# Decoder layer on one core: attention as one chain of 17 slots per batch across batches

**Profiler page.** How to read it: one execution, slowest core, us unless ns; L and a number is a source line. 1 busy time by engine, 2 the same in 40 slices (tenths; PEclk the granted TensorE clock), 3 DMA queues, 4 the chain that set the end, 5 groups by cost and what they waited for, 6 DMA issues and landing times.

```text
span 1937.6 us, 27034 instructions
## 1 busy us (share of the span) xinstructions
PE 1863.5 (96%) x8320; PEld 1163.1 (60%) x8320; DVE 1245.3 (64%) x2511; ACT 795.5 (41%) x1499; POOL 328.2 (17%) x310
## 2 busy tenths in 40 slices
PE   6999989998999989888999999999999999999999
PEld 4667656766676657555555555555555555555555
DVE  5778877787878867676755555555555555555543
ACT  3777557773777556564322222222222222222221
POOL 2322222222222212221110111101101110111100
PEclk9999999999999999999999999999999999999999
DMA  7767457663676367873111211112111211121102
GB/s 179 159 143 143 88 121 145 143 135 71 145 148 143 88 128 142 133 131 75 49 49 49 58 44 50 50 51 60 38 49 49 65 35 49 50 61 39 50 19 87
DMA packets 436258, 170.06 MB, mean 88 GB/s; under 512 B 358120, under 2 KB 411112, under 8 KB 436200
## 3 DMA queue, kind: packets, MB, share of 16 engines
q1 hardware_dynamic: 436200, 169.42, 39.1%
HBM read 79.44 MB, written 4.98 MB: 44 GB/s over the span
## 4 chain that ended last, share of the span: by engine, by line
PE 52%; DVE 0%; issue 0%; ACT 0%
PE bank L190 17%; PE bank L192 17%; PE bank L191 17%; PE bank L390 0%; DVE x L1517 0%; DVE act_buf L1502 0%; DVE inter_lo L1510 0%; ACT inter_hi L1455 0%
## 5 line engine op out<-in xcount | busy, mean ns | idle before, releaser
L1445 ACT ACTIVATE act_buf<-bank,row_now 128x512 f32<-128x512 f32 x128 | 87.9, 687 | 477.0 <-PE bank L192 477.0
L1127 DVE SCALAR_TENSOR_TENSOR prob<-prob,rinv 128x512 f16<-128x512 f32 x272 | 236.4, 869 | 64.7 <-ACT prob L961 63.8
L961 ACT ACTIVATE prob<-prob,rinv 128x512 f16<-128x512 f32 x272 | 196.1, 721 | 132.6 <-DMA turned<-prob 66.1
L362 POOL TENSOR_TENSOR dq_w<-dq_turned,scale_cols 128x512 f32<-128x512 f16 x90 | 105.7, 1175 | 828.3 <-DMA dq_turned<-dq_codes 787.0
L951 ACT ACTIVATE prob<-bank,neg_max 128x512 f32<-128x512 f32 x272 | 186.0, 684 | 96.2 <-DVE neg_max L1133 90.3
L190 PE MATMUL bank<-wd_hi,inter_hi 128*128 128x512 f32 x512 | 224.6, 439 | 0.8 <-DVE x L1517 0.8
L1502 DVE SCALAR_TENSOR_TENSOR act_buf<-bank,row_now,act_buf 128x512 f32<-128x512 f32 x128 | 95.9, 750 | 189.7 <-PE bank L192 189.7
L1455 ACT ACTIVATE inter_hi<-act_buf 128x512 fp32r<-128x512 f32 x128 | 80.9, 632 | 303.6 <-DVE act_buf L1502 303.6
L1133 DVE TENSOR_REDUCE neg_max<-bank 128x1 f32<-128x512 f32 x272 | 186.4, 685 | 23.9 <-PE bank L192 20.5
L192 PE MATMUL bank<-wd_hi,inter_lo 128*128 128x512 f32 x512 | 200.3, 391 | 0.0
L191 PE MATMUL bank<-wd_lo,inter_hi 128*128 128x512 f32 x512 | 198.9, 389 | 0.0
(11 more groups left out here) (158 smaller groups left out, 3413.0 us busy)
## 6 DMA issues: line engine op xcount, KB each, us to landing
scale_cols<-scales_T SPq DMA_DIRECT2D x96, 256.0 KB
wq_st<-in_L_attn_Wq_dram SPq DMA_DIRECT2D x64, 256.0 KB, 3.1
wo_st<-in_L_attn_Wo_dram SPq DMA_DIRECT2D x64, 256.0 KB, 3.0
turned<-prob SPq DMA_TRANSPOSE x272, 3.1
x<-in_x_dram SPq DMA_DIRECT2D x4, 1024.0 KB, 9.7
packed<-L_ffn_gate_W_packed_dram SPq DMA_DIRECT2D x16, 256.0 KB, 2.9
packed<-n_L_ffn_up_W_packed_dram SPq DMA_DIRECT2D x16, 256.0 KB, 3.0
packed<-L_ffn_down_W_packed_dram SPq DMA_DIRECT2D x16, 256.0 KB, 4.1
```

Of the source, the lines that this page charges most:

```text
L362: ins = pool.tensor_tensor(dq[2][n % 2], dq[1][n % 2], scale_cols[:, n % 3, :], ALU.mult)
L961: act.activation(prob16[:, j % 2, 0, :], prob[:, j % 2, :], ACT.Copy, scale=rinv14[:, p, j:j + 1]).then_inc(p_hi16_made, 1)
L1127: dve.scalar_tensor_tensor(out=prob16[:, j % 2, 1, :], in0=prob[:, j % 2, :], scalar=rinv14[:, p, j:j + 1], in1=prob16[:, j % 2, 0, :], op ...
L1445: act.activation(act_buf[n][:], product_banks(g, b, n)[0][:], ACT.Gelu_apprx_tanh, scale=row_now[:, gp, n, 0:1]).then_inc(gelu_made, 1)
```

**Starting point.**

| what | value |
|---|---|
| time, median of 3 runs | 1941.86 us (1937.66 to 1942.22) |
| profiled execution | 1939.4 us, span 1937.6 us |
| PE busy | 1863.5 us, 96% of the span |
| DVE busy | 1245.3 us, 64% |
| ACT busy | 795.5 us, 41% |
| POOL busy | 328.2 us, 17% |
| first transpose of the second normalisation (L875) | 235.8 us from the start |
| last transpose of the second normalisation | 903.1 us from the start |

**Computes.**

```python
# x: (4, 512, 512) float32, ctx: (4, 512, 256) float32
x = x + attn(layernorm(x))             # 16 heads of 128; one shared key and value (multi-query)
x = x + xattn(layernorm(x), ctx)       # see below
x = x + ffn(layernorm(x))              # 4096 wide, weights of 4-bit codes with scales

def attn(h):
    q = (h @ Wq + bq).reshape(B, S, 16, 128); k = h @ Wk + bk; v = h @ Wv + bv
    p = softmax(einsum('bnhd,bmd->bnhm', q, k) / sqrt(128))
    return einsum('bnhm,bmd->bnhd', p, v).reshape(B, S, 2048) @ Wo + bo

def xattn(h, ctx):                     # ctx -> query, key -> 512 x 512 softmax; h @ softmax
    query = ctx @ xWq.T + xbq; key = ctx @ xWk.T + xbk
    return einsum('bln,bmn->blm', h, softmax(einsum('bnd,bmd->bnm', query, key)))

def ffn(h):
    return (gelu_tanh(h @ Wg.T) * (h @ Wu.T)) @ Wd.T
```

**Patch.** The batches' pipelines are joined into one chain. A batch is 17 slots. Slot s of batch b holds the queries of head s; work that lags by 1, 2, 3 or 4 slots belongs to the previous batch in the first slots (`owner`), and the weights of the next batch's heads are fetched ahead (`ahead`). `first_heads` and the iterations 17 to 19 of a batch are gone, but for the last batch. The transposes of the first normalisation of batch b+1 stand in slot 16, keys and values in slots 0 and 1, the context's transposes and products in slots 1 and 2. The sum x + attention and the statistics of the second normalisation stand in slots 3 and 4 of the next batch; it is scaled in slot 5, split into two float16 parts in slot 6, and turned by DMA instead of PE. The cross product of batch b-1 is one tile per slot in slots 8 to 11 and uses the bank `ps_pv`. The third normalisation's statistics follow in slots 9 to 12. The projection's first pass starts its sum by itself, and the matmuls of zeros are gone. The last batch's second normalisation and cross product stay as they were. At the start, x comes in four tiles with a semaphore each, other loads have semaphores of their own and another order; the later batches' x comes a tile per slot; the scales are turned in batch 0 instead of the last batch. The loops over heads are written out; a loop over batches 1 and 2 is left.

```diff
-    LN1, CTX, KEY, VALT, XQ, XK = 0, 4, 6, 7, 8, 9
+    LN1, KEY, VALT, CTX, XQ, XK = 0, 4, 5, 6, 8, 9
...
-    LOOP0, LOOP1 = 4, H - 2
+    SEAM = 14
+    CROSS_AT, L2_SPLIT, L3_AT = 8, 6, 9
...
+            def owner(b, s, lag, heads, first):
+                h = s - lag
+                if h >= 0:
+                    return (b, h) if h < heads else None
+                h += H + 1
+                return (b - 1, h) if h < heads and not first else None
...
-            ITEM_AT = {(H, 2): 0, (H, 3): 1, (H + 1, 2): 2, (H + 1, 3): 3, (H + 2, 0): CTX, (H + 2, 1): CTX + 1,
-                       (H + 2, 2): KEY}
-            ITEMS_AFTER = (VALT, XQ, XK)
-            ITEM_BANK = [ps_q] * 4 + [ps_s[0], ps_s[1], ps_q, ps_q, ps_s[0], ps_s[1]]
+            ITEM_AT = {(0, 0): KEY, (1, 0): VALT, (1, 3): CTX, (2, 0): CTX + 1, (2, 1): XQ, (2, 2): XK}
+            EVICT_AT = {(0, 1): KEY, (1, 1): VALT, (2, 0): CTX, (2, 1): CTX + 1, (2, 2): XQ, (2, 3): XK}
+            ITEM_BANK = [ps_q] * 6 + [ps_pv] * 4
...
+            def batches(engine, slot):
+                for s in range(SEAM):
+                    slot(0, s, True, False)
+                with engine.Fori(0, B - 2) as b:
+                    for s in range(SEAM, H + 1):
+                        slot(b, s, False, False)
+                    for s in range(SEAM):
+                        slot(b + 1, s, False, False)
+                for s in range(SEAM, H + 1):
+                    slot(B - 2, s, False, False)
+                for s in range(LAST + 1):
+                    slot(B - 1, s, False, True)
...
+                def turn_second_layernorm(b, t):
+                    sp.wait_ge(l2_lo, START + b * NT + t + 1)
+                    if t == 0:
+                        sp.wait_ge(xm_mm, START + b * NT)
+                    sp.dma_start_transpose(l2T[:, t], l2_rows[:, t % 2].rearrange("p a n -> p (a n)"))\
+                      .then_inc(l2_turned[t % 2], 16)
...
     (PE)
+                def slot(b, s, first, last):
+                    out_head, pv_head = owner(b, s, 4, H, first), owner(b, s, 3, H, first)
                     for j in range(NT):
+                        if j == 0 and out_head:
+                            project(*out_head, 0)
+                        if j < 2 and pv_head:
+                            if j == 0 and not first and CROSS_AT < s <= CROSS_AT + NT:
+                                pe.wait_ge(xm_added, START + (b - 1) * NT + s - CROSS_AT)
+                            attend(*pv_head, j)
+                        if j >= 2 and s < H:
+                            queries(b, s, HALVES[j - 2])
...
+                        if owner(b, s, 1, H + 1, first):
+                            scores(*owner(b, s, 1, H + 1, first), j)
+                        if j > 0 and out_head:
+                            project(*out_head, j)
+                        if item_at(b, s, j, last):
...
+                            item(*item_at(b, s, j, last), ITEM_BANK[n])
+                        if j == 2 and not first and CROSS_AT <= s < CROSS_AT + NT:
+                            pe.wait_ge(at_lo_made, START + b * H + s - 2)
+                            cross_product(b - 1, s - CROSS_AT, ps_pv, False)
...
-                        for t in range(NT):
-                            pe.matmul(acc[t][:], zeros[:, 0:P], zeros[:], start=True, stop=False,
-                                      skip_group_check=True)
...
     (DVE, in slot)
+                        if s == 3 and j < 2 and not first:
+                            if j == 0:
+                                dve.wait_ge(bo_added, (b - 1) * NT + NT)
+                            add_attention(b - 1, 2 * j)
+                            add_attention(b - 1, 2 * j + 1)
+                        if s == 3 and j >= 2 and not first:
+                            dve.wait_ge(att_added, (b - 1) * NT + NT)
+                            hold(dve)
+                            layer_norm_stats(dve, stats_index(b - 1, 2), x_tile(b - 1), (2 * j - 4, 2 * j - 3))
+                        if s == 4 and j == 0 and not first:
+                            layer_norm_aggregate(dve, stats_index(b - 1, 2))
+                        if s == L2_SPLIT - 1 and not first:
+                            layer_norm_tile(stats_index(b - 1, 2), j, x_tile(b - 1))
+                        if s == L2_SPLIT and not first:
+                            second_layernorm_lo(b - 1, j)
```

More of the change, by code:

```diff
@@ L102, in decoder_layer @@
         scales_T = nc.dram_tensor("scales_T", (3, P * 512), F32, kind="Internal").ap()
-        x_loaded = [sem("x_first_loaded"), sem("x_rest_loaded")]
+        x_first_loaded = [sem(f"x_first_loaded{t}") for t in range(NT)]
+        x_rest_loaded = sem("x_rest_loaded")
+        kv_loaded = sem("kv_loaded")
+        xw_loaded = sem("xw_loaded")
+        bo_loaded = sem("bo_loaded")
         small_loaded = sem("small_loaded")
@@ L135, in decoder_layer @@
         l2_lo = sem("l2_lo")
+        l2_turned = [sem(f"l2_turned{n}") for n in range(2)]
         l3_mm = sem("l3_mm")
@@ L507, in turned_probabilities, with cross_probabilities, l3_at @@
                 return turned16[:, p, :, c, :], turned16[:, p, :, NT + c, :]
[L509 to L519, removed]
+            def cross_probabilities(c, last):
+                if last:
+                    return turned_probabilities(XH % 2, c)
+                return turned_cross[:, :, c, :], turned_cross[:, :, NT + c, :]
+            def l3_at(s, j):
+                return {(H, 2): 0, (H, 3): 1, (H + 1, 2): 2, (H + 1, 3): 3}.get((s, j))
             def split_count(b, n):
                 return START + b * SPLITS + (n + 1 if n < VALT else n)
[L525 to L540, removed]
+            def batches(engine, slot):
[10 more added lines that the diff above has]
+                    slot(B - 1, s, False, True)
             scales_raw = [packed[:, n, :].bitcast(F32) for n in range(3)]
@@ L547, in _ @@
             def _(sp):
[L548 to L567, removed]
@@ L585, in iteration @@
[L585 to L610, removed]
@@ L612, in _ @@
[L612 to L620, removed]
+                        turned = turned_cross[:, j]
+                    else:
+                        sp.wait_ge(pv_mm, prior(b, H, h))
+                        turned = turned16[:, h % 2, j]
@@ L622, in keep_scales, with load_scales @@
+                def load_scales():
+                    with nc.allow_non_contiguous_dma(reason="scales"):
+                        for n, src in enumerate((gate_s_in, up_s_in, down_s_in)):
+                            sp.dma_start(scales_raw[n].rearrange("p (n k) -> p n k", k=src.shape[1]),
+                                         src.rearrange("(n p) k -> p n k", p=P)).then_inc(scales_loaded, 16)
                 def keep_scales():
@@ new lines, in _ @@
+                for t in range(NT):
+                    load_x(0, t, x_first_loaded[t])
+                sp.dma_start(wkv[:, 0], wk_in.rearrange("(c p) d -> p c d", p=P)).then_inc(kv_loaded, 16)
+                sp.dma_start(wkv[:, 1], wv_in.rearrange("(c p) d -> p c d", p=P)).then_inc(kv_loaded, 16)
+                load_wq(0, 0)
+                with nc.allow_non_contiguous_dma(reason="biases as columns, once"):
+                    for dst, src in (
+                        (bk[:], bk_in.rearrange("(p a) -> p a", a=1)),
+                        (bv[:], bv_in.rearrange("(p a) -> p a", a=1)),
+                        (xbq[:], xbq_in.rearrange("(p a) -> p a", a=1)),
+                        (xbk[:], xbk_in.rearrange("(p a) -> p a", a=1)),
+                    ):
+                        sp.dma_start(dst, src).then_inc(small_loaded, 16)
+                    for n in range(2):
+                        half = slice(n * H // 2, (n + 1) * H // 2)
+                        sp.dma_start(bq[:, half], bq_in.rearrange("(h d) -> d h", d=HD)[:, half])\
+                          .then_inc(small_loaded, 16)
@@ L649, in _ @@
+                load_wq(0, 1)
+                sp.dma_start(xw[:, 0, :], xwq_in).then_inc(xw_loaded, 16)
+                sp.dma_start(xw[:, 1, :], xwk_in).then_inc(xw_loaded, 16)
+                sp.dma_start(ctx_sb[:], ctx_dram[0]).then_inc(ctx_loaded, 16)
+                sp.dma_start(bo[:], bo_in.partition_broadcast(P)).then_inc(bo_loaded, 16)
+                load_scales()
                 for b in range(B):
-                    batch(b, b < B - 1)
+                    for s in range(LAST + 1 if b == B - 1 else H + 1):
+                        slot(b, s, b == 0, b == B - 1)
@@ new lines, in prepare_scales @@
+                def prepare_scales():
+                    pool.wait_ge(scales_loaded, 48)
+                    pool.wait_ge(rows_prepared, 4)
+                    for n in range(2):
+                        raw = scales_raw[n].rearrange("p (n k) -> p k n", k=D // BLK)
+                        cols = scale_cols[:, n, :].rearrange("p (k n) -> p k n", k=D // BLK)
```

(195 more changed lines are left out.)

652 lines of the change are left out of this document (239 added, 413 removed).

**Estimate beforehand.** PE was taken to bound the kernel within a batch. Savings at seams, transposes, zeros, last batch and start made 52 us; less 10 us coming back, 42 us less: 1899 us, range 1878 to 1923.

**After the run.** The edit cost 1.1% of the run time.

The changed kernel takes 1960.53 us (median of 4 runs, 1958.72 to 1965.32); the kernel before takes 1939.76 us beside it (median of 4). The ratio is 1.0112 with a 95% interval of 1.0086 to 1.0137: it is slower by 1.1%. 1899 us was predicted, and slower had a chance of 0.07.

A forecast was written before the change was run, and what follows sets the result against it.

The forecast's parts named there:

- keeps PE supplied at the seams: At the three seams between batches, the joined chain was to keep PE supplied and save 27 us in all.
- strongest way to slower: Softmax chain falls behind PE in the fuller slots: 1.2 us lost in each of 51 slots, 61 us, ending near 1961 us.
- 9 us lost at each seam: At each of three seams between batches PE was said to lose 9 us, 27 in all, which the chain saves.
- thin windows: Profile stretches with missing matmuls: 38 missing, 8 us, near 470 us; 24 missing, 5 us, near 710 us.
- 3 us for transposes and zeros: Second normalisation's transposes leave PE for three batches, saving 6 us; sixteen matmuls of zeros go, saving 4 us.
- give-back: Time coming back because slots 3, 5, 6, 13 and 16 give DVE more work: 10 us for three batches.
- 3 us per batch for slot 3: Slot 3 gives DVE 5.5 us of sums and statistics with 2.4 us spare, so PE waits about 3 us.
- the stretch near 710 us: Read as a seam between batches: one stretch lacks 24 matmuls, 5 us, at a granted clock of 0.66.
- 5 were predicted for the start: At the kernel's start, earlier and split loads should give 5 us.
- unpacking of weights in the last batch: PE gets 36 matmuls per 10 us instead of 46, about 18 us lost; a 10 us cross product fills part.

**Why the prediction was wrong.**

**The main cause: a wait in slot 6 that the prediction never priced.** The prediction said that one chain across the batches keeps PE supplied at the seams. The chain instead got a new hole, in the slot that splits and turns the second normalisation. With only two staging buffers for its four tiles, ACT waits there for two DMA turns, 6.1 and 6.9 us in batch 1 and 37.5 us in three batches, and the turns stand in SP's program behind turns of probability tiles that ACT itself has still to supply. The softmax chain stops with ACT: PE waits 5.7, 5.6 and 5.3 us for the queries' low part in batches 1 to 3, then 3.8, 4.0 and 2.9 us more for ACT's work on a score tile, and slot 6 lasts 23.5, 23.4 and 22.1 us where 11.0 is the usual. With a buffer for each of the four tiles and all else as it was the kernel took 1926.9 us instead of 1960.5; with the two buffers kept and tiles 2 and 3 merely split one slot later it took 1926.3 us. Both have all the turns and all the work. So 34 us of the miss are this wait, and without it the change is faster than the kernel before (0.9934, 0.9917 to 0.9951).

The code of the change showed it: the split of tile 2 waits for `l2_turned`, which counts a turn that SP issues only after the probability tile of the same step. The prediction counted durations of instructions and never followed a wait across ACT, DVE, SP and back. Its strongest way to slower named the softmax chain and the DMA turns between its tiles, but as a load spread over the batch, 1.2 us lost in each of 51 slots. That is not what happened: a slot with nothing but its heads' work kept its 11.0 us, and this loss sits in one slot of each batch. That the sum came to 1961 us, the measured time, is luck.

**TensorE's clock made it deeper.** While PE stood idle for 5.7 us behind ACT's first wait, the granted clock fell, to 0.68 from 300 to 310 us and to 0.66 from 530 to 550 us: matmuls that start 0.23 us apart in a full stretch now start 0.43 us apart, as PE's timeline of the kernel after shows.

```profile
306.30 0.79 PE L196 MATMUL bank<-kT_hi,q_hi 128*128 128x512 f32 x1 [5.74 <-DVE q_lo L1135]
306.89 0.63 PE L197 MATMUL bank<-kT_lo,q_hi 128*128 128x512 f32 x1
307.32 0.63 PE L198 MATMUL bank<-kT_hi,q_lo 128*128 128x512 f32 x1
```

That is the lower of TensorE's two levels, 1.2 GHz in place of 2.4. The Trainium skill, "TensorE: Matmul & The Clock Gate", section "What's actually happening", says that idleness halves the array's clock and activity gives it back; the trace agrees, 0.43 against 0.23 us. With a buffer for each tile, and with the split a slot later, the clock stays at 1.00 in these stretches. PE's six waits above add up to 27.3 us, and with four buffers the three slots 6 are together 32.7 us shorter. The difference, 5 us, is an estimate of what the lower clock cost there.

**The seams: right in kind, wrong in what comes back.** The prediction took 9 us lost at each seam of the kernel before from its thin windows, added 3 us for transposes and zeros, and gave back 3.3 us per batch for VectorE's fuller slots. A batch should thus have become 8.7 us shorter than 214.2. With the wait removed, the third batch (batch 2, counted from 0) takes 212.4 us, only 1.8 less. The loss at the seam was there: a batch of the kernel before has 628 float32r matmuls that start 0.232 us apart at full pace, 240 float16 ones at 0.216 us and 40 transposes at some 0.11 us, which is 202 us, and it took 214.2. But the give-back was mis-sized: with a buffer for each tile the work of batch 2 needs 199 us by the same count, so 13 us are lost, where the prediction's own terms leave 6.

The give-back holds 3 us per batch for slot 3 and next to nothing for the other slots. Slot 3 was priced about right. With 64 of 512 columns in the eight VectorE instructions of the sum and the statistics, slot 3 fell by 3.1 us in each batch and the kernel by 7.3 us. The miss is in the other slots. Counted by the matmuls that start between its marks, batch 2 with four buffers loses 2.9 us in slot 1, 2.6 in slot 3, 1.4 in each of slots 5 and 16, 2.9 in slots 8 to 11 together, and 0.4 to 0.8 in each of slots 2, 6 and 7. In slot 1 PE's longest wait is for DVE again, in front of the context's transposes (batch 1, four buffers):

```profile
243.28 0.65 PE L785 MATMUL bank<-ident,ctx_sb 128*128 128x128 f32 x4 [2.59 <-DVE wd_lo L1081]
```

No run tests any of these slots but slot 3.

**One thin row was no seam.** The prediction read the stretch near 710 us, 22 matmuls at a clock of 0.66, as the third seam. It lies in slot 3 of the last batch, which lasts 17.5 us where slot 3 of the earlier batches lasts 10.0. There SP writes the turned scales to DRAM and waits 7.1 us for them to land before it issues the next probability tile's turn, and ACT waits with it:

```profile
712.85 0.72 ACT L961 ACTIVATE prob<-prob,rinv 128x512 f16<-128x512 f32 x1 [7.15 <-DMA turned<-prob]
```

The change moved this write into batch 0 and dropped SP's wait for it. The stall moved too: in the kernel after, the turn issued just behind the write holds SP's queue for 5.08 us, ACT waits 6.7 us for it, and slot 6 of batch 0 lasts 16.5 us in place of 11.0 (16.2 to 17.1 in the four other variants). No run leaves this write out.

```profile
84.84 5.08 SPq L592 DMA_TRANSPOSE turned<-prob  x1
...
93.81 0.72 ACT L975 ACTIVATE prob<-prob,rinv 128x512 f16<-128x512 f32 x1 [6.74 <-DMA turned<-prob]
```

**The loop was not thought of.** The chain is written out and jumps back once, over 17 slots of code. At that jump, in batch 1, ACT stood still for 4.1 us with nothing in the profile to wait for, and two slots of 11.0 us lasted 15.4 and 10.6 us in the kernel with four buffers. With the loop written out they lasted 11.0 us each, and the kernel took 1917.5 us instead of 1926.9; only 4 us of these 9 are located at the jump. The kernel before, which loops over batches too, shows such an idle time of ACT at its first two seams, where it jumps back, and not at the third, where the loop ends:

```profile
261.27 0.69 ACT L951 ACTIVATE prob<-bank,neg_max 128x512 f32<-128x512 f32 x1 [2.09 <-issue]
...
475.48 0.69 ACT L951 ACTIVATE prob<-bank,neg_max 128x512 f32<-128x512 f32 x1 [2.08 <-issue]
```

Slot 1 lasts 17.6 us in the two batches where such a jump falls into it, and 15.7 us in the last, without one. So part of the loss at the old seams looks like a jump's too, though no run tests that, and the change kept one of the two jumps. The Trainium skill, "Runtime: NRT & Kernel Launch", section "Instruction fetch mechanics", says that a taken branch to code outside the two pages at hand waits for a fetch. This fits the idle 4.1 us; no run here shows the fetch itself.

**What held.** The first score tile comes 6.5 us sooner (34.1 to 27.6 us), where 5 were predicted for the start. The feed-forward part is unchanged (1058.8 and 1058.4 us). The unpacking of weights in the last batch was estimated at 18 us lost; slots 9 to 14 of the kernel before lose 19 us by the count of matmuls. Batch 2's cross product does hide in part behind it: slots 8 to 14 of the last batch take 100.3 us with four buffers, where they took 96.4 before, though they now hold 48 matmuls or 10.4 us more.

The account of the 61.5 us between 1899 and 1960.5: 34 us are the wait in slot 6, and 9 went with the loop over batches, 4 of them at its jump. The remaining 18 us show in the profiles of the kernel before and of the kernel with both removed. There batches 0 to 2 take 624.2 us instead of 639.1, and 10.4 of these 14.9 us are only the cross product handed on to the last batch; so 4.5 us are won where the prediction's terms give 27 (27 + 6 + 4 - 10). Of the 22.5 us missing, 5.9 are slot 6 of batch 0, behind the scales' write, and the rest is lost in the fuller slots, by causes that no run tests. The start and the last batch, which the scales' write has left, gave 4 to 5 us more than forecast.

**What to carry to other kernels.**

Before a piece of side work is put into a full pipeline, follow each of its waits around through all the queues that it crosses: a staging buffer that is filled again within the same slot makes the engine that feeds the pipeline wait for a transfer, and an in-order issuing queue adds every transfer that the program has put ahead of it. The cure costs no time: a buffer per tile, or half the tiles a slot later, each gave 34 us. The Trainium skill, "Perfetto Trace Analysis", section "Optimization Strategy", says that the same gap repeating on an engine that should be full can mean too few buffers; the trace agrees, with one slot of 22 to 24 us in place of 11 in each of three batches. The split moved by a slot shows that more buffers are not the only cure.

And price every slot that gets added work, not only the fullest. The one slot that the prediction worked out was right within a microsecond; the others, put at next to nothing, cost more than it did. Before a thin stretch is put down to a seam, look at what the idle engines wait for in it.

**What was not expected of the hardware.**

- Jumping back once over a long, written-out loop body left ACT idle for 4.1 us in the kernel with four buffers (2.3 to 4.0 us in the other kernels with that loop), and the kernel without the jump took 9.4 us less; the two slots at the jump account for 4.0 us.
- How long a transfer's issue holds the issuing queue is not constant. A turn's issue takes 1.24 us as a rule, and the one just behind the write of the scales took 5.08 us (84.84 us; 5.1 to 5.3 us in the other variants). The issue of one 256 KB load (`wo_st`, at 297.12 us) took 1.86 us, where the median of its 64 issues is 0.57 us. Each such time is added to the wait for a transfer behind it. The causes stay open.
